# Two attention layers on eight cores: where in a head the projections, maxima, values and denominators stand, the order of copies in the queue, and output blocks ahead

**Trace summary.** The page is one execution under the profiler, slowest core; times in us unless marked ns, Lnnn a source line. Parts: engine busy times, 40 slices in busy tenths (PEclk is TensorE's granted clock), DMA queues, the critical chain, the costliest instruction groups (busy, mean ns, idle before and its releaser), DMA issues.

```text
span 578.5 us, 7415 instructions; the slowest of 8 cores (573.5 to 578.5 us)
## 1 busy us (share of the span) xinstructions
PE 520.5 (90%) x2837; PEld 316.4 (55%) x2837; DVE 331.6 (57%) x398; ACT 235.4 (41%) x303; POOL 258.5 (45%) x146
## 2 busy tenths in 40 slices
PE   8969989999999889886999998999898999988697
PEld 5447655455446545443678675445554555444366
DVE  4844254645665666847474635473568456684743
ACT  2802334623554454552146334353356335536210
POOL 2801044461866368790043103638095818676000
PEclk9989999999999999987999999999999999999799
DMA  8051020030014001011010303002200300000004
GB/s 247 10 145 36 19 54 2 22 98 10 18 48 118 1 19 56 2 54 37 0 37 16 94 1 73 1 1 81 49 19 19 99 11 19 13 7 20 2 0 145
DMA packets 14082, 24.63 MB, mean 43 GB/s; under 512 B 3168, under 2 KB 6240, under 8 KB 14048
## 3 DMA queue, kind: packets, MB, share of 16 engines
q1 hardware_dynamic: 13904, 23.90, 15.0%
q10 hardware_dynamic: 144, 0.26, 0.1%
HBM read 10.51 MB, written 2.10 MB: 22 GB/s over the span
## 4 chain that ended last, share of the span: by engine, by line
PE 68%; DVE 16%; issue 6%; ACT 4%; POOL 2%; DMA 2%; SPq 1%; ACTq 0%; DVEq 0%; POOLq 0%
PE slot L998 22%; PE out L1197 20%; PE slot L1185 11%; DVE mx L775 8%; PE out L998 6%; PE slot L1065 5%; DMA kyh<-kxh 2%; DVE o_nat L922 2%; PE slot L1074 2%; DVE ql L768 2%; ACT probs L727 1%; DVE sum_dve L901 1%; POOL w_lo L560 1%; PE slot L1087 1%; DVE recips L959 1%
## 5 line engine op out<-in xcount | busy, mean ns | idle before, releaser
L775 DVE TENSOR_REDUCE mx<-slot 128x2 f32<-128x1024 f32 x128 | 153.2, 1223 | 120.6 <-PE slot L1065 120.0
L727 ACT ACTIVATE probs<-slot 128x1024 f32<-128x1024 f32 x128 | 128.5, 1020 | 134.9 <-PE slot L1185 134.1
L600 POOL TENSOR_TENSOR sum_pool<-sum_pool,probs 128x1024 f32<-128x1024 f32 x68 | 164.3, 2416 | 17.7 <-ACT probs L727 13.2
L1197 PE MATMUL out<-probs,v_sb 128*64 128x512 f32 x512 | 118.6, 605 | 8.9 <-DVE o_nat L922 8.9
L600 POOL TENSOR_TENSOR sum_pool<-sum_dve,probs 128x1024 f32<-128x1024 f32 x14 | 33.4, 2389 | 173.0 <-PE slot L1087 117.3
L1197 PEld LDWEIGHTS out<-probs,v_sb 128*64 128x64 f32 x512 | 36.0, 138 | 72.9 <-issue 60.4
L1185 PE MATMUL slot<-qh,kxh 64*128 64x512 f32 x128 | 55.7, 435 | 21.8 <-DVE recips L959 10.3
L1065 PE MATMUL slot<-kxh,qh 64*128 64x512 f32 x128 | 55.8, 449 | 18.1 <-DVE ql L768 6.4
L560 POOL TENSOR_TENSOR w_lo<-w_stage,w_hi 128x512 fp32r<-128x512 f32 x28 | 37.6, 1363 | 62.9 <-ACT w_hi L624 62.9
L1185 PE MATMUL slot<-qh,kyh 64*128 64x512 f32 x128 | 56.9, 445 | 0.0
L1065 PE MATMUL slot<-kyh,qh 64*128 64x512 f32 x128 | 56.9, 457 | 0.0
(11 more groups left out here) (115 smaller groups left out, 834.6 us busy)
## 6 DMA issues: line engine op xcount, KB each, us to landing
w_stage<-weights SPq DMA_DIRECT2D x15, 512.0 KB, 4.0
kyh<-kxh SPq DMA_DIRECT2D x32, 128.0 KB, 2.3
kyl<-kxl SPq DMA_DIRECT2D x32, 128.0 KB, 2.3
recips<-dens SPq DMA_DIRECT2D x96, 32.0 KB, 1.9
y<-x_res SPq DMA_DIRECT2D x8, 256.0 KB, 2.4
x_res<-x SPq DMA_DIRECT2D x3, 512.0 KB, 10.1
sum_pool<-weights SPq DMA_DIRECT2D x1, 512.0 KB, 12.4
x_res<-x ACTq DMA_DIRECT2D x1, 256.0 KB, 3.5
```

What stands on the lines that cost most here:

```text
L600: gp.tensor_tensor(sum_pool[:, :], (sum_dve if first else sum_pool)[:, :], probs_of(layer, h, tile)[:, :], ALU.add).then_inc(adds_pool, 1)
L727: sc.activation(probs_of(layer, h, j)[:, :].rearrange("p (n c) -> p n c", n=HALVES), slot_ps[SLOT_OF[layer]["scores", h, j]][:, :, :], ACT ...
L775: v.reduce_max(mx[:, t:JT:JT // HALVES, n], slot_ps[SLOT_OF[layer][item]][:, :, :], axis=AX.X).then_inc(dve_drained, 1)
L1197: done = mm(o_ps[h % 2][rows_of(half), :], v_sb[:, j, h * D:(h + 1) * D], probs_of(layer, h, j)[:, half_of(half)], start=(j == 0), stop=(j ...
```

**Old kernel.**

- time, median of 3: 579.62 us (578.31 to 581.51)
- the profiled execution: 580.29 us
- its span, slowest core: 578.5 us (cores 573.5 to 578.5)
- granted TensorE clock, by core: 0.979 to 0.984
- TensorE busy: 520.5 us, 90%
- VectorE busy: 331.6 us, 57%
- GpSimd busy: 258.5 us, 45%
- ScalarE busy: 235.4 us, 41%
- chain of waits that ended last: PE 68%, DVE 16%, issue 6%, ACT 4%, POOL 2%, DMA 2%

**Computes.**

```python
b, c, h, w = x.shape                       # 8, 512, 32, 32
x_norm = _group_norm(x, norm_w, norm_b)    # 32 groups
qkv = jnp.einsum('bchw,oc->bohw', x_norm, qkv_w) + qkv_b[None, :, None, None]
qkv = qkv.reshape(b, 3, heads, hd, h * w)  # 8 heads of 64
q, k, v = (qkv[:, 0], qkv[:, 1], qkv[:, 2])
attn = jnp.einsum('bhdi,bhdj->bhij', q * scale, k)
attn = jax.nn.softmax(attn, axis=-1)
out = jnp.einsum('bhij,bhdj->bhdi', attn, v)
out = jnp.einsum('bchw,oc->bohw', out.reshape(b, c, h, w), proj_w) + proj_b[None, :, None, None]
return x + out
```

**Patch.** The step strings are new. The keys of the next pair are projected in step 2 of even heads, its queries in step 0 of odd heads. The last four value tiles of a head move from step 0 to step 1 of the next head, the first four to step 5 in even heads and stay in step 4 in odd ones. Denominators move from step 4 to step 1, and those of head 6 leave by ScalarE and the copy through DMA like the others. VectorE's first add stands in another step, reciprocals in step 2, the normalization in step 6 of the next head (it was step 2 of the one after). The copies of a layer's first keys are queued before the load of weight chunk QK2. Six output blocks run ahead where it was five, and the statistics of the next layer's first tiles stand at other places among the output blocks.

```diff
--- before.py
+++ after.py
@@ -79,10 +79,11 @@
 
 
 
-EVEN_STEPS = ["S m V m", "S K m", "S m", "S Q m", "S m V D m", "S m", "S R", "S"]
-ODD_STEPS = ["S m V m", "S m", "S m", "S m", "S m V D m", "S m", "S R", "S"]
-LAST_STEPS = ["S V", "S", "S", "S", "S V D", "S", "S", "S"]
-VALUES_AT = {0: (-1, range(4, JT)), 4: (0, range(4))}
+EVEN_STEPS = ["S m", "S m m V D", "S m", "S m K", "S m", "S m m V", "S R", "S"]
+ODD_STEPS = ["S Q", "S V D m m", "S m", "S m", "S m m V m", "S m", "S R", "S"]
+LAST_STEPS = ["S", "S V D", "S", "S", "S V", "S", "S", "S"]
+BEHIND = (-1, range(4, JT))
+VALUES_AT = [{1: BEHIND, 5: (0, range(4))}, {1: BEHIND, 4: (0, range(4))}]
 
 
 def q_parts(pair):
@@ -124,7 +125,7 @@
                     items.append(("max", h + 1, maxima))
                     maxima += 1
                 elif token == "V":
-                    back, tiles = VALUES_AT[j]
+                    back, tiles = VALUES_AT[h % 2][j]
                     if h + back >= 0:
                         items.append(("values", h + back, tuple(tiles)))
                 elif token in "KQ":
@@ -154,13 +155,13 @@
 
 OUT_ITEMS = [(m, n) for m in range(KT) for n in range(HALVES)]
 OUT_BANK = [{item: (2 * first + n) % (2 * SLOT_COUNT) for n, item in enumerate(OUT_ITEMS)} for first in NEXT_SLOT]
-AHEAD = OUT_ITEMS[:5]
+AHEAD = OUT_ITEMS[:6]
 
 
 GROUPS_AT = [{(0, 0, 1): [("var", 1)], (0, 1, 1): [("mean", 2)], (1, 0, 1): [("var", 2)], (1, 1, 1): [("mean", 3)], (2, 0, 1): [("var", 3)]},
              {(0, 0, 0): [("mean", 2)], (0, 0, 3): [("var", 2)], (1, 0, 0): [("mean", 3)], (1, 0, 2): [("var", 3)]}]
 
-OUT_GROUPS_AT = {(2, 1, 3): [("mean", 0)], (3, 0, 1): [("var", 0)], (3, 1, 0): [("mean", 1)], (3, 1, 1): [("var", 1)]}
+OUT_GROUPS_AT = {(3, 0, 0): [("mean", 0)], (3, 0, 2): [("var", 0)], (3, 1, 0): [("mean", 1)], (3, 1, 2): [("var", 1)]}
 
 
 POOL_START = [
@@ -177,31 +178,30 @@
 
 
 
-SPREAD = HEADS - 2
+SPREAD = HEADS - 1
 PIECES = 2
 
 
 
-SPLIT_AT = {(1, 3): QK2, (3, 3): QK3, (4, 2): WO0, (5, 3): WO1, (6, 5): CHUNKS + QK0, (7, 3): CHUNKS + WV0}
-
-
-O_HIGH_AT = {(3, 3): 0, (5, 3): 1, (7, 3): 2}
-O_LOW_AT = {(3, 4): 0, (5, 4): 1, (7, 4): 2}
-
-
-ADD_AT = 2
-RECIP_AT = 5
-NORMALIZE_AT = 2
-LAST_NORMALIZE_AT = 1
-LAST_RECIP_AT = 5
+SPLIT_AT = {(1, 4): QK2, (3, 4): QK3, (4, 4): WO0, (5, 4): WO1, (6, 4): CHUNKS + QK0, (7, 3): CHUNKS + WV0}
+
+
+O_HIGH_AT = {(3, 2): 0, (5, 2): 1, (7, 2): 2}
+O_LOW_AT = {(3, 3): 0, (5, 3): 1, (7, 3): 2}
+
+
+ADD_AT = ((3, "max"), (1, "values"))
+ADD_2_AT = 4
+RECIP_AT = 2
+NORMALIZE_AT = (6, JT - 1)
 
 
 def for_act(item):
-    return item[0] in ("v", "mrow") or (item[0] == "den" and item[1] < SPREAD)
+    return item[0] in ("v", "mrow", "den")
 
 
 def for_dve(item):
-    return item[0] == "max" or (item[0] == "den" and item[1] >= SPREAD)
+    return item[0] == "max"
 
 
 def filled_for_act(layer):
@@ -502,23 +502,24 @@
 
                 if layer == 0:
                     ahead(QK1)
+                swap(layer, 0)
                 ahead(QK2)
-                swap(layer, 0)
                 ahead(QK3)
                 swap(layer, 1)
+                spread(layer, 0)
                 ahead(WO0)
-                spread(layer, 0)
+                spread(layer, 1)
                 swap(layer, 2)
-                spread(layer, 1)
+                spread(layer, 2)
                 ahead(WO1)
-                spread(layer, 2)
+                spread(layer, 3)
                 swap(layer, 3)
                 ahead(CHUNKS + QK0)
-                spread(layer, 3)
+                spread(layer, 4)
                 ahead(CHUNKS + WV0)
-                spread(layer, 4)
+                spread(layer, 5)
                 ahead(CHUNKS + WV1)
-                spread(layer, 5)
+                spread(layer, 6)
                 ahead(CHUNKS + QK1)
             for i, (m, n) in enumerate(OUT_ITEMS):
                 sp.wait_ge(outs_drained, len(OUT_ITEMS) * (LAYERS - 1) + i + 1)
@@ -590,10 +591,7 @@
                         pool.wait_ge(w_split, splits_upto(BESIDE))
                     if layer > 0 or h > 0:
                         before = (layer, h - 1) if h > 0 else (layer - 1, LAST - 1)
-                        if before[1] >= SPREAD:
-                            pool.wait_ge(filled_dve, HALVES * upto("filled_dve", before[0], ("den", before[1])))
-                        else:
-                            pool.wait_ge(filled_act, upto("filled_act", before[0], ("den", before[1])))
+                        pool.wait_ge(filled_act, upto("filled_act", before[0], ("den", before[1])))
                 else:
                     pool.wait_ge(adds_pool, adds_upto("pool", layer, h, tile - 1))
                 pool.wait_ge(exps_done, steps(layer, h, tile))
@@ -911,8 +909,6 @@
 
                 if h == LAST:
                     dve.wait_ge(last_recips, layer + 1)
-                elif h >= SPREAD:
-                    dve.wait_ge(dve_drained, upto("dve", layer, ("den", h)))
                 else:
                     dve.wait_ge(recips_spread, 16 * SPREAD_DMAS * (layer * SPREAD + h + 1))
                 if h % 2 == 0 and layer * PAIRS + h // 2 > 0:
@@ -947,29 +943,18 @@
                             elif item[0] in "KQ":
                                 for part in parts_of(item):
                                     low(layer, part, slot_ps[SLOT_OF[layer][item]][:, part[2], :])
+                            if h < LAST and (j, item[0]) == ADD_AT[h % 2]:
+                                add(layer, h, 1)
                         if h == LAST:
                             if j > 0:
                                 add(layer, h, j)
-                            if j == LAST_NORMALIZE_AT:
-                                normalize(layer, SPREAD - 1)
-                            if j == LAST_RECIP_AT:
-
-                                den = ("den", h - 1)
-                                dve.wait_ge(filled_dve, HALVES * upto("filled_dve", layer, den))
-                                v.reciprocal(recips[:, :], slot_ps[SLOT_OF[layer][den]][:, 0, :]).then_inc(dve_drained, 1)
-                                normalize(layer, h - 1)
-                        else:
-                            if j == ADD_AT:
-                                for tile in TILES["dve"][h]:
-                                    if tile == 1:
-                                        add(layer, h, tile)
-                            if h == LAST - 1 and j == ADD_AT + 1:
-                                add(layer, h, 2)
-                            if h > 0 and j == RECIP_AT:
-                                for piece in range(PIECES):
-                                    reciprocal(layer, h - 1, piece)
-                            if h > 1 and j == NORMALIZE_AT:
-                                normalize(layer, h - 2)
+                        elif h == LAST - 1 and j == ADD_2_AT:
+                            add(layer, h, 2)
+                        if h > 0 and j == RECIP_AT:
+                            for piece in range(PIECES):
+                                reciprocal(layer, h - 1, piece)
+                        if h > 0 and j == NORMALIZE_AT[h == LAST]:
+                            normalize(layer, h - 1)
 
                 dve.wait_ge(last_filled, layer + 1)
                 v.reciprocal(recips[:, :], bank[O0]).then_inc(last_recips, 1)
@@ -1079,13 +1064,9 @@
                 slot, h = SLOT_OF[layer][item], item[1]
                 claim_for(layer, item, 2 * slot, 2 * slot + 1)
                 pe.wait_ge(adds_pool, adds_upto("pool", layer, h, JT - 1))
-                if h >= SPREAD:
-                    for half in range(HALVES):
-                        mm(slot_ps[slot][rows_of(half), 0, :], ones[:, :], sum_pool[:, half_of(half)], start=True, stop=True).then_inc(filled_dve, 1)
-                else:
-                    for c in range(QUARTERS):
-                        done = mm(slot_ps[slot][c * QP:(c + 1) * QP, 0, 0:QN], ones[:, 0:QP], sum_pool[:, c * QN:(c + 1) * QN], start=True, stop=True)
-                    done.then_inc(filled_act, 1)
+                for c in range(QUARTERS):
+                    done = mm(slot_ps[slot][c * QP:(c + 1) * QP, 0, 0:QN], ones[:, 0:QP], sum_pool[:, c * QN:(c + 1) * QN], start=True, stop=True)
+                done.then_inc(filled_act, 1)
 
             def last_denominators(layer):
 
@@ -1239,9 +1220,9 @@
                                 denominators(layer, item)
                 most = range(PAIRS - 1)
                 out_part(layer, *AHEAD[0], most)
-                for tile in VALUES_AT[0][1]:
+                out_part(layer, *AHEAD[1], most)
+                for tile in BEHIND[1]:
                     values(layer, LAST, tile)
-                out_part(layer, *AHEAD[1], most)
                 last_denominators(layer)
                 for m, n in AHEAD[2:]:
                     out_part(layer, m, n, most)
```

**Outcome.** Run time stayed within half a per cent, up by 0.44%.

The changed kernel takes 582.74 us (median of 20; before 580.37 us on the same chips). The ratio to the kernel before is 1.0044, 95% interval 1.0025 to 1.0063: slower by 0.44%, where 553.5 us was forecast.

A forecast was written before the change was run, and what follows sets the result against it. TensorE was taken to bound the kernel, busy 520.5 of 578.5 us. Removed stalls of 31 us, against some 3 us of new waits and about 2 us between layers, gave net 26 us: 553.5 us, between 544 and 566 us.

The forecast's parts named there:

- half of TensorE's waits: Head loop, both layers: of TensorE's waits on maxima (9.9 us) and queries' low parts (6.4 us), half goes, 8 us gained.
- each pair of heads to gain 2 to 3 us: Head loop: share of the 31 us gain falling inside each pair of heads, a pair lasting 55.3 us before.
- The strongest case against it: Even heads: GpSimd's late-started chain misses denominators by some 3 us, costing 40 us, giving 590 us; chance of slower 0.05.
- 3 us were charged for it: Head loop: some 3 us of new waits expected because GpSimd's sums for the denominators are wanted sooner.
- about 18 us between the denominators: Odd-to-even heads: denominators wanted about 18 us after the last ones, with GpSimd's adds (14.5 us) and weight split (2.7 us) between.
- The 3.4 us reciprocal in the last head: Last head, both layers: its hold on a slot, 10.3 us of stalls, goes because those denominators leave by ScalarE.
- the values' 8.9 us for the normalization: Head loop, both layers: normalizing in the next head's step 6 clears the output bank in time, 8.9 us gained.
- The key copies first in the queue: Both layers together: key copies no longer stand behind a weight load, gaining 4 of 5.8 us.
- The sixth output block ahead: Between the layers: it moves the first residuals about 2 us later, where VectorE's residuals and statistics set the pace.

**Why the prediction was wrong.**

The kernel was forecast at 553.5 us, 544 to 566, and measured at 582.74 us: slower than before by 0.44% instead of faster by 4.6%.

**The main cause.** Besides what the forecast priced, the change moved VectorE's two low parts of the attention output (the output of the pair of heads before is split into a high and a low part in heads 3, 5 and 7) one step forward, from step 4 of the head to step 3. In heads 3 and 5 of both layers they now stand behind two reciprocals (1.7 us) and ahead of the maxima whose PSUM slot TensorE wants next. At the same time GpSimd's adds, released three steps earlier by the earlier denominators, run beside them, and the low parts take 3.4 us instead of 1.4 us. TensorE stands 4.3 us, and behind that its granted clock is at half (1.2 instead of 2.4 GHz) for a while, so that the next 16 matmuls take 4.8 to 6.5 us where they take 3.65 us at full clock. The proof is one change of place: with the high and low parts made in steps 0 and 1 instead of 2 and 3, and nothing else touched, the changed kernel took 556.9 us, 0.961 of the kernel before (0.9584 to 0.9635), and the pairs of heads with the defect took about 54 us instead of 58.8 to 60.2 us. Whether the low parts' old step, 4, would have done as well wasn't tried.

**The step that failed.** The forecast took half of TensorE's waits for VectorE's maxima (9.9 us) and for the low parts of the queries (6.4 us) as a gain, 8 us, and never counted VectorE's queue step by step in an odd head. The queries' waits did go, to 0.9 us at most. The waits for the maxima grew from 9.9 to 29.6 us, and to 16.1 us even with the low parts moved away, so this term gave nothing in the better kernel and cost about 13 us in the measured one. The forecast expected each pair of heads to gain 2 to 3 us; pairs 1 and 2 (heads 2 to 5) of the two layers lost 3.5 to 4.9 us each, 17.4 us in all, which took back the 16.2 us gained elsewhere. With the low parts moved they gain only 1.2 to 1.4 us each.

**The strongest case against it was near, but for another reason.** It named GpSimd's chain of adds as the danger, through late denominators in most heads. That wait came in the last pairs of heads only, 3.8 us in layer 0 and between 3.8 and 5.3 us in both layers together, by core, where 3 us were charged for it. The interval that the forecast gave the chain, about 18 us between the denominators of an odd and an even head, was too short: where nothing stalls it is 23.2 us. GpSimd's larger harm was done through VectorE: with GpSimd idle beside the low parts the stall fell from 4.3 to 2.3 us. The Trainium skill, page "SBUF — State Buffer", section "Who interferes with whom", says that a VectorE instruction with two SBUF inputs contends with a GpSimd instruction that reads SBUF, and calls the ports that the two share an exclusive lock. This case agrees for scalar_tensor_tensor: 0.75 us alone, 2.83 us when it started 0.6 us into a GpSimd add of 2.8 us, and it ended 0.6 us after that add.

**The clock was left out.** The half-clock cost was in the sum neither as a loss nor as a gain. Filling the stall with 16 spare matmuls removed the half clock behind it: ratio 0.9857 (0.9824 to 0.989). The time from the exponential of step 4 to that of step 5 in heads 3 and 5 was then 9.6 us instead of 11.0 to 12.7. Of the 22.6 us that the low parts' place costs in the four pairs, 8.9 us are the clock, 13.7 us the standing. In the kernel before, too, the clock was at half for a while in the last head of each layer, in every core, behind the 5.1 us for which TensorE waited for the long reciprocal; so removing that wait could give more than the wait itself.

**What was right, and what only in part.** The 3.4 us reciprocal in the last head held a slot for 5.1 us in each layer; those 10.3 us of waits are gone, and so are the values' 8.9 us for the normalization. Of these 19 us, 16.4 stood in the last pairs of the two layers (heads 6 and 7), which gained 3.3 and 5.7 us, 9.0 us in all. All of TensorE's waits there fell from 18.1 to 11.2 us only, since new ones came: 3.8 us for GpSimd in layer 0, 1.5 us in layer 1 in six of eight cores, and 4.4 us for maxima where there were 1.2. The key copies first in the queue were to give 4 us; TensorE's wait for them fell from between 4.2 and 5.9 us to between 1.8 and 3.2 us in seven cores, and was 5.6 us in the eighth. The start of the kernel gained 2.4 us in this profile, and 3.4 to 4.5 us in those of the five experiments, whose start is the same code. The sixth output block ahead was to cost 2 us between the layers; that stage gained 0.7 us, and the end of the kernel 2.1 us. In the kernel before, the half clock of the last heads reached 1.5 to 2.8 us into that stage and filled 2.8 to 4.9 us of the end, in the changed one 0.7 us at most; what the sixth block gives or costs by itself wasn't tested. The forecast, 553.5 us, is near the 556.9 us with the low parts moved, but that is partly luck, as its terms were off by several us in both directions.

**A cure that wasn't one.** Moving the reciprocals from step 2 to step 4 instead, to shorten the same queue, gave 615.96 us. The low parts then met two GpSimd adds and took 4.9 us, and the normalization waited 5.0 us for the copied reciprocals. How the loss of 33 us divides between the two wasn't tested. Which instruction leaves the queue matters less here than what the remaining ones then meet.

**What to carry to other kernels.**

When work is moved, count the queue of the engine that frees the buffers between two of its releases, not its busy share: VectorE was busy 57% here in both kernels, and four gaps of 5 us between two releases, one in each of four heads, cost 22.6 us, more than all the rest of the change gave. When a producer is released earlier, ask which instructions of other engines its work will now overlap. Read the granted clock behind every stall of a few microseconds: where the change makes or removes such a stall, price the matmuls behind it at the other clock too.

**What the runs showed of the hardware.**

- A stall of TensorE of only 2.3 us, after a stretch of short matmuls with small waits, was followed by half the granted clock in 28 of 32 cases (the step with the stall took 9.8 to 11.5 us instead of 8.4 us). Every stall of 3.8 us or more in the head loop, of both kernels, was.
- Sixteen useless matmuls (3.96 us) put into a stall of 4.3 us kept the clock at full and gained 8.9 us over the four pairs of heads.
- A VectorE scalar_tensor_tensor of 128x512 with both tensors in SBUF took 0.75 us alone, 1.75 us beside a GpSimd weight split and 2.83 us beside a GpSimd add. The trace shows it as busy, so the wait appears in no list of waits, only in the duration.
